# Cross attention with its weighted sums one step later, and FP4 weights loaded in the stage before

## The chip, the core and the metric

The kernel runs on one core of a Trainium2 chip. TensorE does matrix products and transposes into PSUM, VectorE and ScalarE work on what comes out, GpSimd (POOL) does a few small things, and SyncE issues DMAs. The engines run side by side, each in the order of its own program, and wait for each other on semaphores. The metric is the device time of one execution in microseconds; the median of several runs counts.

## What is computed

Four layers, each with an attention and a feed-forward part, on x of 8 x 256 x 256 with a context of the same shape. The change touches the first three parts:

```
x = x + tanh(g_xattn[0]) * fast_attention(layernorm(x), ctx, ctx)    # softmax over channels
x = x + tanh(g_ffn[0])   * fp4_ffn(layernorm(x), w_gate, w_up, w_down)
x = x + tanh(g_xattn[1]) * cross_attention(layernorm(x), ctx, Wq, Wk, Wv, Wo, bo)
...
def fp4_linear(x, w):      # FP4 in blocks of 16 along the last dimension
    return einsum('bsk,nk->bsn', fp4(x), fp4(w))
h = silu(fp4_linear(x, w_gate)) * fp4_linear(x, w_up)      # 704 wide
return fp4_linear(h, w_down)
...
sim = einsum('bihd,bjhd->bhij', q, k) * scale              # 16 heads of 64
out = einsum('bhij,bjhd->bihd', softmax(sim), v)
return out.reshape(b, n, h * d) @ Wo + bo
```

Five more parts follow (mixture of experts, local attention, an integer feed-forward, a scan, a ternary feed-forward). Their code is not touched.

## The kernel before

The stages run one after the other with a barrier between them. Every tile is 128 rows; x has 16 tiles, two per batch. All engine programs are written out by hand, so the order of the code is the order on each engine.

**Key/value units.** The keys and values of cross attention depend on the context alone. Their products are cut into 64 units (8 per batch) and put as filler beside other work, in the three stages ahead of cross attention: `kv.make` on TensorE (L354 and L359), `kv.keep` on ScalarE (L378, a copy out of PSUM), `kv.store` on SyncE. `KV_FAST` = 9 units go with the fast attention, `KV_WEIGHTS` = 15 with the FP4 weights, the other 40 with the FP4 feed-forward. Batch 0's stay on the core; the others go to memory and come back in cross attention.

**Fast attention.** SyncE loads x and context batch by batch (L450, L451), and between them the three projection weights (`kv.load`).

**FP4 weights.** At the stage's start SyncE loads the three weights into `nat` and `down_in` (L734 to L737), GpSimd pads them, and VectorE quantizes them: a chain of some ten instructions per weight (class `Fp4`), with one step, `find_above`, on ScalarE (L673). VectorE runs through gate, up and down interleaved. ScalarE's list holds key/value copies ahead of the `find_above` steps. TensorE does key/value units and then turns the weights (L805), which ScalarE copies (L826).

**FP4 feed-forward.** For each tile t TensorE does: `turn_x(t + 1)`, `gate_up(t + 1)`, a unit at "a", `turn_h(t)` with a unit at "b" in its middle, `down(t)`, a unit at "c". Units stand at a, b and c in odd tiles and at a and b in even ones, and at a and c ahead of tile 0. ScalarE copies turned x (L953), applies SiLU and copies turned h. VectorE quantizes x two tiles ahead and h. The first two x tiles are quantized at the stage's start.

**Cross attention.** 64 steps, one per batch and pair of heads, written as one `walk` that every engine follows with its own functions. In step g come scores(g + 1), a slot for other work, turn(g - 1), another slot, weigh(g - 1). On TensorE, scores are L1198, turn is eight transposes of the normalised weights (L1210), weigh the weighted sums (L1223). On VectorE, scores are four row maxima (L1317), turn a copy of one half of the turned weights, `eT` (L1339), and weigh is `normalise(g + 1)` (L1325, L1330) and then the copy of the weighted sums, `aoT` (L1347). ScalarE does exponentials and copies the other half of `eT`. `eT`, the sums' PSUM banks and the turned banks are two each. The slots, 16 per batch, hold the next batch's transposes of x (slot 0, L1168) and its four query projections (3, 5, 8, 10; L1178), and the two output projections of the batch before (2 and 6; L1186), with the next norm at 9.

Of the kernel before, what the change touches and what calls it, by code (L numbers as in the profile page):

```python
# [12 lines left out]
P = 128  # L13
# [381 lines left out]
KV_WEIGHTS = 15  # L395
# [22 lines left out]
def stage_fast_attention(nc, core, ins):  # L418
# [4 lines left out]
    with ExitStack() as ctx:  # L423
# [269 lines left out]

def stage_fp4_ffn(nc, core, ins):
# [6 lines left out]
    with ExitStack() as outer:  # L701
# [3 lines left out]
        offset = sto.sb("offset", [P, 1])  # L705
        with ExitStack() as ctx:
            st = Stage(nc, ctx, "f4p")
            nat = st.sb("nat", [P, 2, FT, D])
            down_in = st.sb("down_in", [P, 2, FF])
# [5 lines left out]
            padded, w_in = st.sem("padded"), [st.sem(f"w_in{j}") for j in range(4)]  # L715
# [15 lines left out]
            @block.sync  # L731
            def _(sp):
                for w, name in enumerate(("L0_ffn_w_gate", "L0_ffn_w_up")):
                    sp.dma_start(nat[:, w, 0:FT - 1, :], ins[name][0:FULL, :].rearrange("(r p) k -> p r k", p=P)  # L734
                                 ).then_inc(w_in[w], 16)
                    sp.dma_start(nat[0:FF - FULL, w, FT - 1, :], ins[name][FULL:FF, :]).then_inc(w_in[w], 16)
                sp.dma_start(down_in[:, :, :], ins["L0_ffn_w_down"].rearrange("(r p) k -> p r k", p=P)  # L737
                             ).then_inc(w_in[2], 16)
                for u in range(KV_FAST, KV_FAST + KV_WEIGHTS):
                    kv.store(sp, u)  # L740

            @block.vector
            def _(dve):
# [38 lines left out]
                        [P, 2, FF // 16, 16]), ALU.mult).then_inc(quantd.ready, 1)  # L782

# [9 lines left out]
            def _(pe):  # L793
# [23 lines left out]
            def _(act):  # L817
# [14 lines left out]
                quant[1].find_above(act, 0, offset[:, :])  # L832
                keep(9, 10)
                copy(0, 2)
                quantd.find_above(act, 0, offset[:, :])
                copy(2, 4)
                keep(10, 12)
                copy(4, 8)
                keep(12, 15)
                copy(8, len(parts))  # L840

        with ExitStack() as ctx:
            st = Stage(nc, ctx, "f4")
            norm = Norm(core, st)
            quant, quanth = Fp4(nc, st, "q", D), Fp4(nc, st, "qh", FF)
            xq = st.sb("xq", [P, 2, D])
# [32 lines left out]
            def _(pe):  # L879
# [3 lines left out]

                pe.wait_ge(padded, 1)
# [46 lines left out]

                make(-1, "a")
                turn_x(0, 0)
                gate_up(0, 0)
                make(-1, "c")
                for t in range(TILES):
                    if t + 1 < TILES:
                        turn_x(t + 1, (t + 1) % 2)
# [3 lines left out]
                    down(t, t % 2)  # L942
                    make(t, "c")

            @block.scalar
            def _(act):
# [29 lines left out]

                keep(-1, "a")
                quant.find_above(act, 0, offset[:, :])
                copy_x(0, 0)
                quant.find_above(act, 1, offset[:, :])  # L980
                silu(0, 0)
                keep(-1, "c")
                quant.find_above(act, 2, offset[:, :])
                quanth.find_above(act, 0, offset[:, :])
                for t in range(TILES):
                    if t + 1 < TILES:
                        copy_x(t + 1, (t + 1) % 2)
# [5 lines left out]
                    if t + 1 < TILES:  # L993
                        quanth.find_above(act, t + 1, offset[:, :])
                    keep(t, "c")

            @block.vector
            def _(dve):
# [14 lines left out]
                for n in range(2):  # L1013
                    quant.find_max(dve, n, core.xn[:, n, :])
                    quant.find_scale(dve, n)
                    quant.invert(dve, n)
                    quant.shrink(dve, n)
                    quant.divide(dve, n, core.xn[:, n, :])
                    quant.find_binade(dve, n)
                    quant.round_up(dve, n)  # L1020
                    quant.round_down(dve, n)
                    quant.multiply(dve, n, xq[:, n, :])
# [50 lines left out]
def stage_cross_attention(nc, core, ins):  # L1073
# [10 lines left out]
    with ExitStack() as ctx:  # L1084
# [24 lines left out]
        def walk(scores, fill, turn, weigh):  # L1109
# [5 lines left out]
            def between(b, slot):  # L1115
# [5 lines left out]
                if b >= 1:  # L1121
                    if slot in (2, 6):
                        fill(b - 1, "o", slot // 4)
                    elif slot == 9:
# [3 lines left out]
            for g in range(ALL_PAIRS + 1):  # L1128
# [5 lines left out]
                if g >= 1:  # L1134
# [3 lines left out]
                if g >= 1:  # L1138
                    weigh(g - 1)
# [147 lines left out]
        def _(dve):  # L1287
# [1983 lines left out]
def build(nc, ins, out):  # L3271
    with ExitStack() as ctx:
# [8 lines left out]
        with ExitStack() as early:  # L3281
            core.kv = KeysValues(nc, core, ins, early)
            for f in FIRST:
                f(nc, core, ins)
# [16 lines left out]
FIRST = [stage_fast_attention, stage_fp4_ffn, stage_cross_attention]  # L3301
# [26 lines left out]
```

## Time and profile before

| | us |
|---|---|
| median of 3 runs | 2288.92 (2286.91 to 2290.08) |
| the profiled execution | 2290.26, its span 2288.5 |
| TensorE busy | 1876.3 (82% of the span) |
| VectorE busy | 1305.1 (57%) |
| ScalarE busy | 827.7 (36%) |

The shares are averages over stages that differ. The span's first 62 us are the fast attention, the next 43 the FP4 weights, then come the FP4 feed-forward to 348 and cross attention to about 741. A stage is read from its timeline: which engine waits there, and for what. In the rows, the idle time ahead of an instruction stands in brackets, with what ended it. Matrix products in f32 show as two rows' worth of instructions each, so a group of four stands as x8.

### The profile page before, as it was taken

The page shows a single profiled execution, that of the slowest core. Times are in us where ns is not written, and L with a number is a line of the kernel's source. Part 1 is how long each engine was busy: PE and PEld are TensorE (multiplying, and loading weights), DVE is VectorE, ACT ScalarE, POOL GpSimd, SP SyncE. Part 2 cuts the span into 40 slices and gives each one's busy share as a digit, 9 for nine tenths or more (in the row PEclk, how much of TensorE's full clock was granted, in tenths as well). Part 3 has the DMA queues.
Part 4 walks back from the last instruction along what each step waited for, and adds up shares of the span by engine and source line. Part 5 has one row for each costly group of instructions (what it writes and reads, how often), then busy time and mean ns, then how long its engine had stood idle before and what let it go on. Part 6 is the DMA issues. An engine that isn't in the chain of part 4 may idle for free. (4 is left out here: it accounts for less than half of the span.)

```text
span 2288.5 us, 39670 instructions
## 1 busy us (share of the span) xinstructions
PE 1876.3 (82%) x13712; PEld 1516.7 (66%) x13713; DVE 1305.1 (57%) x4699; ACT 827.7 (36%) x2239; POOL 265.6 (12%) x435
## 2 busy tenths in 40 slices
PE   8789997888886999999999959949608879999255
PEld 6456665566655999999999848835307757777123
DVE  7667665666776221111111525784585379999766
ACT  3333334544543111111111117833575134444255
POOL 2011112000000050000000733400002300000210
PEclk9899998999999999999999978978858979999588
DMA  3311111111100822222220211110000311111101
GB/s 129 116 37 47 47 51 63 40 72 38 38 38 1 280 79 78 78 80 79 79 78 23 77 59 55 38 43 0 0 0 0 112 40 32 43 37 21 55 1 37
DMA packets 104573, 126.99 MB, mean 55 GB/s; under 512 B 31840, under 2 KB 83560, under 8 KB 102632
## 3 DMA queue, kind: packets, MB, share of 16 engines
q1 hardware_dynamic: 93272, 109.35, 14.3%
q0 software_dynamic: 3072, 8.39, 1.2%
q10 hardware_dynamic: 8080, 7.35, 1.0%
q8 instruction: 83, 1.36, 0.3%
q14 instruction: 66, 0.54, 0.1%
HBM read 86.39 MB, written 34.54 MB: 53 GB/s over the span
## 5 line engine op out<-in xcount | busy, mean ns | idle before, releaser
L1655 DVE TENSOR_TENSOR me_h<-me_sg,me_ps_u 128x512 f32<-128x512 f32 x106 | 72.5, 687 | 278.5 <-PE me_ps_u L1497 278.5
L1618 ACT ACTIVATE me_sg<-me_ps_g 128x512 f32<-128x512 f32 x106 | 63.3, 597 | 372.5 <-PE me_ps_g L1497 372.5
L1258 ACT ACTIVATE ca_e<-ca_scored,ca_neg_max 128x256 f32<-128x256 f32 x256 | 127.2, 499 | 138.6 <-DVE ca_neg_max L1317 138.6
L1497 PE MATMUL me_ps_g<-me_x_turned,me_w 128*128 128x128 f32 x1184 | 144.5, 276 | 0.5 <-ACT me_x_turned L1622 0.5
L1497 PE MATMUL me_ps_u<-me_x_turned,me_w 128*128 128x128 f32 x1184 | 144.3, 275 | 0.0
L1497 PEld LDWEIGHTS me_ps_g<-me_x_turned,me_w 128*128 128x128 f32 x1184 | 140.7, 192 | 3.0 <-issue 1.4
L1504 PE MATMUL me_ps_y<-me_w,me_h 128*128 128x256 f32 x592 | 140.1, 380 | 0.0
L1497 PEld LDWEIGHTS me_ps_u<-me_x_turned,me_w 128*128 128x128 f32 x1184 | 138.2, 192 | 0.0
L1317 DVE CUSTOM_DVE_ANT_0 ca_scored<-ca_main,ca_mask_add 128x256 f32<-128x256 f32 x256 | 93.2, 421 | 45.0 <-PE ca_main L1198 45.0
L2769 ACT ACTIVATE sc_y_all<-ss_v 128x16 f32<-128x16 f32 x256 | 60.9, 238 | 159.4 <-DVE ss_v L2832 159.3
L1504 PEld LDWEIGHTS me_ps_y<-me_w,me_h 128*128 128x128 f32 x592 | 107.0, 191 | 11.3
L2917 PE MATMUL ss_idle<-ident 128*128 128x128 f32 x648 | 90.6, 287 | 0.0
L2801 DVE SCALAR_TENSOR_TENSOR ss_left<-ss_nq,ss_v 128x16 f32<-128x16 f32 x446 | 90.5, 203 | 0.1
L2315 PE MATMUL ig_ps<-if_wT,ig_xT 128*128 128x384 f32 x256 | 86.5, 493 | 0.0
L2531 PE MATMUL id_ps_h<-ident,id_h 128*128 128x128 f32 x96 | 14.5, 292 | 87.0 <-DVE id_h L2554 87.0
L2917 PEld LDWEIGHTS ss_idle<-ident 128*128 128x128 f32 x648 | 79.9, 196 | 6.5 <-issue 3.4
L2032 ACT ACTIVATE la_e<-la_scores,la_mx 128x128 f32<-128x128 f32 x256 | 70.5, 419 | 32.4 <-DVE la_mx L2074 32.4
L1812 POOL DMA_INDIRECT me_rows<-moe_y_list,me_slot x32 | 31.3, 980 | 419.0 <-DVE carrier L81 410.8
L1674 DVE COPY me_y<-me_ps_y 128x256 f32<-128x256 f32 x37 | 15.7, 425 | 108.0 <-PE me_ps_y L1504 108.0
L1330 DVE TENSOR_SCALAR ca_e<-ca_e,ca_rsums 128x256 f32<-128x256 f32 x256 | 75.7, 360 | 2.2
L2531 PEld LDWEIGHTS id_ps_h<-ident,id_h 128*128 128x128 f32 x96 | 12.3, 151 | 89.4 <-DVE id_h L2554 87.0
L1210 PE MATMUL ca_turned<-ident,ca_e 128*128 128x128 f32 x512 | 68.0, 276 | 2.3 <-DVE ca_e L1330 2.3
(434 smaller groups left out, 4462.4 us busy)
## 6 DMA issues: line engine op xcount, KB each, us to landing
me_w<-in_L_ffn_w_e SPq DMA_DIRECT2D x24, 1024.0 KB, 8.9
ss_gb<-scan_g_band SPq DMA_DIRECT2D x15, 512.0 KB, 3.7
ca_k_list<-kv_out SPq DMA_DIRECT2D x28, 256.0 KB, 2.4
ca_v_list<-kv_out SPq DMA_DIRECT2D x28, 256.0 KB, 2.4
moe_x_list<-me_zeros SPq DMA_DIRECT2D x1, 5248.0 KB, 21.5
me_x_tile<-moe_x_list SPq DMA_DIRECT2D x38, 128.0 KB, 2.0
moe_y_list<-me_y ACTq DMA_DIRECT2D x37, 128.0 KB, 1.7
ca_kT<-ca_k_list SPq DMA_DIRECT2D x4, 1024.0 KB, 5.7
```

Of the source, the lines that this page charges most:

```text
L1210: last = nc.tensor.transpose(ps[:, jt * S + it * P:jt * S + (it + 1) * P], e[:, g % 3, e_, it, jt * P:(jt + 1) * P], core.ident[:, :])
L1258: nc.scalar.activation(e[:, g % 3, e_, it, :], scored[:, g % 2, e_, it, :], ACT.Exp, scale=-1.0, bias=neg_max[:, g % 2, n:n + 1], accum_ou ...
L1317: last = nc.vector.tensor_tensor_reduce(scored[:, g % 2, e_, it, :], ps[:, it * S:(it + 1) * S], mask_add[:, b, :], -1.0, -NEG, ALU.add, A ...
L1330: last = nc.vector.tensor_scalar(e[:, g % 3, e_, it, :], e[:, g % 3, e_, it, :], rsums[:, par, n:n + 1], None, ALU.mult)
L1497: last = nc.tensor.matmul(ps[:, j * P:(j + 1) * P], w[:, n, kt, f:f + P], x[:, kt, :], start=(kt == 0), stop=(kt == KD - 1))
L1504: last = nc.tensor.matmul(ps_y[:, 0:D], h[:, c, j, :], w[:, f, :], start=(f == 0), stop=(f == FT - 1))
L1618: nc.scalar.activation(sg[:, c, :], ps_g[c][:, :], ACT.Silu).then_inc(done, 1)
L1655: nc.vector.tensor_tensor(h[:, c, :, :].rearrange("p j n -> p (j n)"), sg[:, c, :], ps_u[c][:, :], ALU.mult).then_inc(done[c], 1)
L2032: last = nc.scalar.activation(e[:, n % 2, r, j, :], scores.ps[r][:, j * P:(j + 1) * P], ACT.Exp, bias=mx[:, n % 2, r, j:j + 1])
L2315: last = nc.tensor.matmul(ps[2 * w + c][:, 0:HALF], xT[:, par, kt, :], wT[:, w, kt, c * HALF:(c + 1) * HALF], start=(kt == 0), stop=(kt == ...
L2801: return nc.vector.scalar_tensor_tensor(out, nq[:, t % 2, :].unsqueeze(2).broadcast_to([P, C, n]), 1.0, src, ALU.add, ALU.mult)
L2917: nc.tensor.matmul(idle[:, 0:P], core.ident[:, :], core.ident[:, :], start=True, stop=True)
```

## The change

- Cross attention: weigh(g - 1) in step g becomes weigh(g - 2), with one more step at the end. On VectorE `normalise(g + 1)` moves from weigh to turn. The output projections go to slots 6 and 9, the norm to 11.
- The three FP4 weights get tiles of their own that live through both stages, and SyncE issues their loads in the fast attention, behind x and context. The key weights' load goes from behind batch 2 to behind batch 3, the value weights' from behind 4 to behind 5, the query weights' to the end.
- 12 units instead of 15 in the weights stage, 43 in the feed-forward: at b and c in every fourth tile, at a, b and c in the others.
- The first two x tiles are quantized at the end of the weights stage.
- In the feed-forward, `turn_x(t + 2)` and its copy stand between `down(t)` and the unit at "c".

```diff
-KV_WEIGHTS = 15
+KV_WEIGHTS = 12
...
-                if b in (2, 4, 6):
-                    kv.load(sp, b // 2 - 1)
+                if b in (3, 5):
+                    kv.load(sp, b // 4)
+            core.fp4_weights.load(sp)
+            kv.load(sp, 2)
...
+class Fp4Weights:
...
+        self.nat = st.sb("nat", [P, 2, -(-self.ff // P), D])
+        self.down_in = st.sb("down_in", [P, 2, self.ff])
...
+                for n in range(2):
+                    quant_x.find_max(dve, n, core.xn[:, n, :])
...
+                    quant_x.multiply(dve, n, xq[:, n, :])
...
-                make(0, 10)
+                make(0, 9)
                 turn(0, 4)
+                make(9, 10)
+                turn(4, 8)
                 make(10, 12)
-                turn(4, 8)
-                make(12, 15)
                 turn(8, len(parts))
...
-                    if unit < kv.ALL and where in ("ac" if t < 0 else "abc" if t % 2 else "ab"):
+                    if unit < kv.ALL and where in ("ac" if t < 0 else "abc" if t % 4 else "bc"):
...
+                turn_x(0, 0)
                 make(-1, "a")
-                turn_x(0, 0)
                 gate_up(0, 0)
+                turn_x(1, 1)
                 make(-1, "c")
+                pe.wait_ge(padded, 1)
                 for t in range(TILES):
                     if t + 1 < TILES:
-                        turn_x(t + 1, (t + 1) % 2)
                         gate_up(t + 1, (t + 1) % 2)
                     make(t, "a")
                     turn_h(t, t % 2)
                     down(t, t % 2)
+                    if t + 2 < TILES:
+                        turn_x(t + 2, t % 2)
                     make(t, "c")
...
-            for g in range(ALL_PAIRS + 1):
+            for g in range(ALL_PAIRS + 2):
...
-                if g >= 1:
-                    weigh(g - 1)
+                if g >= 2:
+                    weigh(g - 2)
...
+                if g + 1 < ALL_PAIRS:
+                    normalise(g + 1)
 
             def weigh(g):
                 b, p = divmod(g, PAIRS)
-                if g + 1 < ALL_PAIRS:
-                    normalise(g + 1)
                 dve.wait_ge(av_done, g + 1)
```

The order on three engines, of the kernel before and of the changed one.

TensorE at the start of cross attention, from the first turn on (turn into `ca_turned`, query projection from `kv_wq`, weighted sums into `ca_av`, scores from `kv_kT`), before:

```order
L1210 MATMUL ca_turned<-ident,ca_e 128x128 x8
L1178 MATMUL ca_main<-ca_xT,kv_wq 128x256 x4
L1223 MATMUL ca_av<-ca_eT,kv_v 64x256 x4
L1198 MATMUL ca_main<-kv_kT,ca_qT 128x256 x4
L1210 MATMUL ca_turned<-ident,ca_e 128x128 x8
L1178 MATMUL ca_main<-ca_xT,kv_wq 128x256 x4
L1223 MATMUL ca_av<-ca_eT,kv_v 64x256 x4
```

and with the change:

```order
L1228 MATMUL ca_turned<-ident,ca_e 128x128 x8
L1196 MATMUL ca_main<-ca_xT,kv_wq 128x256 x4
L1216 MATMUL ca_main<-kv_kT,ca_qT 128x256 x4
L1228 MATMUL ca_turned<-ident,ca_e 128x128 x8
L1196 MATMUL ca_main<-ca_xT,kv_wq 128x256 x4
L1241 MATMUL ca_av<-ca_eT,kv_v 64x256 x4
```

The first weighted sums stand behind the second turn instead of the first, and so on in every step.

TensorE in a tile of the FP4 feed-forward with three units (`f_ps_h` turned h, `f_ps_o` down product, `f_kv_ps` unit, `f_ps_x` turned x, `f_ps_g` the next tile's gate product), before:

```order
L914 MATMUL f_ps_h<-ident,f_hq 128x128 x3
L927 MATMUL f_ps_o<-f4w_wdT,f_hT 128x256 x6
L359 MATMUL f_kv_ps<-kv_wv,kv_cT 128x512 x2
L891 MATMUL f_ps_x<-ident,f_xq 128x128 x2
L902 MATMUL f_ps_g<-f4w_wT,f_xT 128x352 x2
```

and with the change:

```order
L939 MATMUL f_ps_h<-ident,f_hq 128x128 x3
L952 MATMUL f_ps_o<-f4w_wdT,f_hT 128x256 x6
L916 MATMUL f_ps_x<-ident,f4w_xq 128x128 x2
L354 MATMUL f_kv_ps<-kv_cT,kv_wk 128x256 x4
L927 MATMUL f_ps_g<-f4w_wT,f_xT 128x352 x2
```

The turn of x has moved ahead of the unit.

ScalarE in the weights stage (`kv_out` copies of units, `f4p_q_above` and `f4p_qd_above` the `find_above` steps of gate, up and down, `f4w_wT` and `f4w_wdT` copies of turned weights), before:

```order
L378 ACTIVATE kv_out<-f4p_kv_ps 128x512 x6
L673 ACTIVATE f4p_q_above<-f4p_q_binade,f4w_offset 128x1536
L378 ACTIVATE kv_out<-f4p_kv_ps 128x512 x3
L673 ACTIVATE f4p_q_above<-f4p_q_binade,f4w_offset 128x1536
L378 ACTIVATE kv_out<-f4p_kv_ps 128x512
L826 ACTIVATE f4w_wT<-f4p_ps 128x384 x2
L673 ACTIVATE f4p_qd_above<-f4p_qd_binade,f4w_offset 128x1408
```

and with the change:

```order
L378 ACTIVATE kv_out<-f4p_kv_ps 128x512 x6
L675 ACTIVATE f4p_q_above<-f4p_q_binade,f4w_offset 128x1536
L378 ACTIVATE kv_out<-f4p_kv_ps 128x512 x3
L675 ACTIVATE f4p_q_above<-f4p_q_binade,f4w_offset 128x1536
L854 ACTIVATE f4w_wT<-f4p_ps 128x384 x4
L675 ACTIVATE f4p_qd_above<-f4p_qd_binade,f4w_offset 128x1408
L378 ACTIVATE kv_out<-f4p_kv_ps 128x512
```

Up to the second `find_above` nothing moves; behind it a unit's copy changes place with the copies of turned weights.

## Rows read from the trace of the kernel before

**Rows 1.** Busy time by stretches, cross attention: stretch, length, busy by engine, clock, DMA.

```profile
370.00:730.00 360.00, 298.10 (x1970) 216.48 (x1971) 252.26 (x998) 178.41 (x589) 11.76 (x30) 1.00 0.10 36
```

**Rows 2.** Timeline of TensorE, cross attention: start, duration, line, what, [idle before].

```profile
492.84 1.14 PE L1198 MATMUL ca_main<-ca_kT,ca_qT 64*128 64x256 f32 x8
...
496.60 1.08 PE L1223 MATMUL ca_av<-ca_eT,kv_v 128*64 128x256 f32 x8 [1.60 <-DVE ca_eT L1339]
497.61 1.14 PE L1198 MATMUL ca_main<-ca_kT,ca_qT 64*128 64x256 f32 x8
...
502.87 1.14 PE L1198 MATMUL ca_main<-ca_kT,ca_qT 64*128 64x256 f32 x8
...
511.20 1.14 PE L1198 MATMUL ca_main<-ca_kT,ca_qT 64*128 64x256 f32 x8
...
513.20 1.89 PE L1178 MATMUL ca_main<-ca_xT,kv_wq 128*128 128x256 f32 x8
...
516.03 1.14 PE L1198 MATMUL ca_main<-ca_kT,ca_qT 64*128 64x256 f32 x8
...
523.70 1.14 PE L1198 MATMUL ca_main<-ca_kT,ca_qT 64*128 64x256 f32 x8
...
529.38 1.14 PE L1198 MATMUL ca_main<-ca_kT,ca_qT 64*128 64x256 f32 x8
```

**Rows 3.** Timeline of VectorE in the plain step of rows 2.

```profile
494.12 0.42 DVE L1317 CUSTOM_DVE_ANT_0 ca_scored<-ca_main,ca_mask_add 128x256 f32<-128x256 f32 x1 [0.74 <-PE ca_main L1198]
...
495.50 0.69 DVE L1339 COPY ca_eT<-ca_turned 128x512 f32<-128x512 f32 x1
...
497.72 0.42 DVE L1347 COPY ca_aoT<-ca_av 128x256 f32<-128x256 f32 x1 [0.28 <-PE ca_av L1223]
```

**Rows 4.** Timeline of TensorE, FP4 feed-forward: tile 1, and gate product 15.

```profile
140.34 1.45 PE L902 MATMUL f_ps_g<-f4w_wT,f_xT 128*128 128x352 f32 x4 [0.47 <-ACT f_xT L953]
...
145.17 1.88 PE L359 MATMUL f_kv_ps<-kv_wv,kv_cT 128*128 128x512 f32 x4
146.89 0.49 PE L914 MATMUL f_ps_h<-ident,f_hq 128*128 128x128 f32 x3
147.83 1.96 PE L359 MATMUL f_kv_ps<-kv_wv,kv_cT 128*128 128x512 f32 x4 [0.45 <-ACT kv_out L378]
...
155.38 1.45 PE L902 MATMUL f_ps_g<-f4w_wT,f_xT 128*128 128x352 f32 x4 [0.74 <-ACT f_xT L953]
...
324.21 1.45 PE L902 MATMUL f_ps_g<-f4w_wT,f_xT 128*128 128x352 f32 x4 [0.74 <-ACT f_xT L953]
```

**Rows 5.** Timeline of TensorE, start of the FP4 feed-forward.

```profile
106.12 3.50 PE L354 MATMUL f_kv_ps<-kv_cT,kv_wk 128*128 128x256 f32 x8 [1.43 <-POOL f_hq L1063]
...
119.31 1.89 PE L354 MATMUL f_kv_ps<-kv_cT,kv_wk 128*128 128x256 f32 x8
...
125.56 2.06 PE L902 MATMUL f_ps_g<-f4w_wT,f_xT 128*128 128x352 f32 x4 [4.14 <-ACT f_xT L953]
```

**Rows 6.** Timeline of VectorE there: x tile 1 from first to last, h of tile 0.

```profile
111.93 0.41 DVE L644 TENSOR_REDUCE f_q_amax<-x_norm 128x16 f32<-128x256 f32 x1
...
115.33 0.42 DVE L690 TENSOR_TENSOR f_xq<-f_q_down,f_q_scale 128x256 f32<-128x256 f32 x1
...
127.57 0.89 DVE L690 TENSOR_TENSOR f_hq<-f_qh_down,f_qh_scale 128x704 f32<-128x704 f32 x1
```

**Rows 7.** Timeline of VectorE, FP4 weights: first, first rounding, last.

```profile
68.21 3.58 DVE L644 TENSOR_REDUCE f4p_q_amax<-f4p_nat 128x96 f32<-128x1536 f32 x2 [6.22 <-DMA f4p_nat<-in_L_ffn_w_gate]
...
80.10 1.75 DVE L678 SCALAR_TENSOR_TENSOR f4p_q_binade<-f4p_q_above,f4p_q_a 128x1536 f32<-128x1536 f32 x1
...
96.76 1.62 DVE L778 TENSOR_TENSOR f4p_natdq<-f4p_qd_above,f4p_qd_scale 128x1408 f32<-128x1408 f32 x1
```

**Rows 8.** Timeline of ScalarE, FP4 weights: the first rounding step.

```profile
77.65 1.57 ACT L673 ACTIVATE f4p_q_above<-f4p_q_binade,f4w_offset 128x1536 f32<-128x1536 f32 x1 [0.18 <-DVE f4p_q_binade L668]
```

**Rows 9.** DMA issues of the first 110 us: the key weights' (KB, us to landing).

```profile
kv_wk<-in_L_xattn_Wk SPq DMA_DIRECT2D x1, 1024.0 KB, 8.1
```

More of the change, by code:

```diff
@@ L691, in multiply, with __init__, load @@
                                      ALU.mult).then_inc(self.ready, 1)
+class Fp4Weights:
+    def __init__(self, nc, ins, ctx):
+        self.ins = ins
+        self.ff = ins["L0_ffn_w_gate"].shape[0]
+        st = Stage(nc, ctx, "f4n")
+        self.nat = st.sb("nat", [P, 2, -(-self.ff // P), D])
+        self.down_in = st.sb("down_in", [P, 2, self.ff])
+        self.w_in = [st.sem(f"w_in{j}") for j in range(3)]
+    def load(self, sp):
+        rows, full = self.ff // P, self.ff // P * P
+        for w, name in enumerate(("L0_ffn_w_gate", "L0_ffn_w_up")):
+            sp.dma_start(self.nat[:, w, 0:rows, :], self.ins[name][0:full, :].rearrange("(r p) k -> p r k", p=P)
+                         ).then_inc(self.w_in[w], 16)
+            sp.dma_start(self.nat[0:self.ff - full, w, rows, :], self.ins[name][full:self.ff, :]
+                         ).then_inc(self.w_in[w], 16)
+        sp.dma_start(self.down_in[:, :, :], self.ins["L0_ffn_w_down"].rearrange("(r p) k -> p r k", p=P)
+                     ).then_inc(self.w_in[2], 16)
 def stage_fp4_ffn(nc, core, ins):
@@ L714, in stage_fp4_ffn @@
             kv_ps = [st.ps(f"kv_ps{j}", [P, 512]) for j in range(2)]
-            padded, w_in = st.sem("padded"), [st.sem(f"w_in{j}") for j in range(4)]
+            padded = st.sem("padded")
             filled, copied = st.sem("filled"), st.sem("copied")
@@ L732, in _ @@
             def _(sp):
[L733 to L738, printed above, removed]
                 for u in range(KV_FAST, KV_FAST + KV_WEIGHTS):
@@ L782, in _ @@
                         [P, 2, FF // 16, 16]), ALU.mult).then_inc(quantd.ready, 1)
+                for n in range(2):
+                    quant_x.find_max(dve, n, core.xn[:, n, :])
+                    quant_x.find_scale(dve, n)
+                    quant_x.invert(dve, n)
+                    quant_x.shrink(dve, n)
+                    quant_x.divide(dve, n, core.xn[:, n, :])
+                    quant_x.find_binade(dve, n)
+                    quant_x.round_up(dve, n)
+                    quant_x.round_down(dve, n)
+                    quant_x.multiply(dve, n, xq[:, n, :])
             @block.gpsimd
@@ L832, in _ @@
                 quant[1].find_above(act, 0, offset[:, :])
+                copy(0, 4)
+                quantd.find_above(act, 0, offset[:, :])
                 keep(9, 10)
-                copy(0, 2)
-                quantd.find_above(act, 0, offset[:, :])
-                copy(2, 4)
+                copy(4, 8)
                 keep(10, 12)
-                copy(4, 8)
-                keep(12, 15)
+                quant_x.find_above(act, 0, offset[:, :])
                 copy(8, len(parts))
+                quant_x.find_above(act, 1, offset[:, :])
         with ExitStack() as ctx:
@@ L975, in keep @@
                         kv.keep(act, units[t, where], kv_ps)
+                copy_x(0, 0)
                 keep(-1, "a")
-                quant.find_above(act, 0, offset[:, :])
-                copy_x(0, 0)
-                quant.find_above(act, 1, offset[:, :])
                 silu(0, 0)
+                copy_x(1, 1)
                 keep(-1, "c")
@@ L994, in _ @@
                         quanth.find_above(act, t + 1, offset[:, :])
+                    if t + 2 < TILES:
+                        copy_x(t + 2, t % 2)
                     keep(t, "c")
@@ L1010, in x_free @@
                     return (x_ps, t - 1) if t >= 2 else None
[L1013 to L1022, printed above, removed]
                 for t in range(TILES):
@@ L1121, in between @@
                 if b >= 1:
-                    if slot in (2, 6):
-                        fill(b - 1, "o", slot // 4)
-                    elif slot == 9:
+                    if slot in (6, 9):
+                        fill(b - 1, "o", slot // 9)
+                    elif slot == 11:
                         fill(b - 1, "n", 0)
             scores(0)
-            for g in range(ALL_PAIRS + 1):
+            for g in range(ALL_PAIRS + 2):
                 b, s = divmod(g, PAIRS)
@@ L1133, in walk @@
                     between(b, 2 * s)
-                if g >= 1:
+                if 1 <= g <= ALL_PAIRS:
                     turn(g - 1)
@@ L3282, in build @@
             core.kv = KeysValues(nc, core, ins, early)
-            for f in FIRST:
-                f(nc, core, ins)
+            with ExitStack() as fp4:
+                core.fp4_weights = Fp4Weights(nc, ins, fp4)
+                stage_fast_attention(nc, core, ins)
+                stage_fp4_ffn(nc, core, ins)
+            stage_cross_attention(nc, core, ins)
         for f in REST:
```

11 lines of the change are left out of this document (3 added, 8 removed).

## The prediction

> **What bounds the kernel now.** I read the busy time by stretches first, then the timelines of TensorE and VectorE in the stages that the diff touches. In 360 us of cross attention TensorE is busy for 298.10, VectorE for 252.26 and ScalarE for 178.41, at a granted clock of 1.00, which is 2.4 GHz [rows 1]: no engine is full, so the order of waits sets the pace. [rows 2] show it on TensorE. A plain step (no projection beside it) runs from the scores at 492.84 to the next at 497.61, 4.77 us, and 1.60 of it is idle ahead of the weighted sums, which wait for VectorE's copy of the turned weights. [rows 3] show why: VectorE begins that copy at 495.50, straight behind the four maxima that it began at 494.12, then normalises the next pair, and waits itself for 0.28 (for those weighted sums) and 0.74 (for the next scores). Each of the two engines waits for the other in every step.
>
> In the FP4 feed-forward stage TensorE is the bound, with small holes: 0.47 or 0.74 us ahead of each tile's gate product, for the copy of turned x, and 0.45 ahead of the second key/value unit [rows 4]. At its start stand larger ones, 1.43 and 4.14 us [rows 5]. In the weights stage ahead of it VectorE sits idle for 6.22 us until the gate weights land [rows 7]. From the experts' stage on the code is the same, and I carry its time over unchanged.
>
> **Cross attention: the weighted sums one step later.** The work is the same; only its order changes. In step g TensorE now does scores(g+1), turn(g-1), weigh(g-2). The copies that weigh(g-2) reads were made a step before, so the wait of 1.60, and the shorter one in steps with a projection ahead of the turn, lose their cause. What is late next? For TensorE a plain step is 4.83 - 1.82 = 3.01 us: a step with a query projection between turn and weighted sums has no wait and takes 4.83 (511.20 to 516.03); the projection is 1.82 of it (513.20 to 516.03 less 1.01 for the sums, 496.60 to 497.61) [rows 2]. For VectorE it is 494.12 to 497.72 without the 0.28 of idle, 3.32, and the copy of the weighted sums, 0.42 by itself, some 0.34 when the next instruction follows on (four maxima start within 1.38): 3.66 [rows 3]. VectorE's chain does not have to wait for TensorE in it: scores(g+1) start once weigh(g-3) is through, by my count 0.6 us before VectorE gets to them, and the turn needs 0.9 us from the normalised weights to its copy, while VectorE has 1.7 us of other work (copy and maxima) in between. So plain steps, and the one with the x transposes, become VectorE's at 3.66; steps with a projection stay TensorE's.
>
> Per batch of 8 steps, before [rows 2]: x step 5.26 (497.61 to 502.87), output and query projection 8.33, query behind the turn 4.83, output alone 7.67, two steps with the query ahead of the turn 5.68 each (523.70 to 529.38), two plain 4.77 each: 46.99. After, with the output projections moved to slots 6 and 9: three steps at 3.66; two queries behind the turn, 4.83 each; an output alone, 8.33 - 1.82 = 6.51; a query and an output, 8.33; one query ahead of the turn without its wait, 4.83. Sum 40.3, so 6.7 less; the first batch (no output projections) and the last (no queries) gain by the same plain steps. Times 8: 53.6 us. The residual of the second output now stands between the normalising and the copy on VectorE, in a step where TensorE has 8.33 us of work, so it costs nothing; without that cover it is 1.1 us a batch. The extra step at the end holds one group of weighted sums that before stood a step earlier: no cost. SyncE's loads of the next batch's keys and values wait for the weighted sums, now a step later, and still have six steps, some 30 us.
>
> **FP4 weights and first x tiles.** The loads move to SyncE's queue of the first stage, behind x and context. On SyncE their five issues stand ahead of that stage's one key/value store, which waits for its unit at the stage's end anyway. Ahead of the key weights now stand 512 KB more: those weights and the 1536 KB ahead of them landed 8.1 us after issue [rows 9], which makes 1.6 us for the 512 KB, and no wait of TensorE for them shows before. The bound is 0 to 2, and I take 0; without the slack in front of the first key product it is the 1.6. VectorE can then start behind the pad, some 4 of its 6.22 us of idle time earlier [rows 7]. But ScalarE's order is not changed: its first rounding step stands behind six key/value copies, was free only 0.18 us before 77.65, and takes 1.57 [rows 8]. So VectorE's next step starts at 77.47 + 1.57 = 79.0 where it started at 80.10 [rows 7]: 1.1 us of the 4 survive. Its chain of weights ended at 96.76 + 1.62 = 98.4, now 97.3; two x tiles of 3.8 us each (111.93 to 115.75) follow [rows 6], to 104.9. TensorE, with three key/value units fewer, is done before. So the stage ends where it did, and the gain is that the next one no longer begins with x.
>
> There TensorE begins at about 105.7 with a turn of x (0.4), a key/value unit at the low clock (3.5, as at 106.12 [rows 5]), and a gate and up product at 4.83 (140.34 to 145.17 [rows 4]): it ends at 114.4, before at 119.31. GpSimd's pad of h, for which TensorE waited 1.43 at the start [rows 5], is now needed only at tile 0's turn of h, long after. VectorE's h followed by 9.15 (127.57 + 0.89 less 119.31 [rows 5, 6]): 123.6. The rest of tile 0 is what follows 146.89 in a tile, 8.49 less its two waits of 0.45 and 0.74 [rows 4]: 7.3, so gate product 2 starts at 130.9 instead of 140.34, 9.5 earlier. From there to gate product 15 it was 183.87 for 13 tiles: seven with three key/value units at 15.04 and six with two at 13.1. Now x is turned ahead of the last unit, whose 1.72 hides its copy: ten tiles at 15.04 - 0.74 = 14.3, three with two units at 14.3 - 1.72 - 0.45 = 12.1, together 179.4, 4.5 less. That holds the three units moved in from the weights stage. Sum 14.0.
>
> **Sum.** 53.6 + 14.0 = 67.6 us. The profiled execution's 2290.26 becomes 2222.7; it stands 1.3 above the median of 2288.92, so the median should be 2221.
>
> **Rivals.** First, VectorE keeps waiting for scores: if the 0.74 and 0.28 stay in its step, a plain step is 4.68 and three of them a batch give back 3.1, 24 us in all: 2245. For it: scores still stand behind weighted sums on TensorE. Against: those no longer wait. Second, buffers. The row at 496.60 shows a wait for data: the copy that ends it began with no idle time of VectorE ahead of it, and was only queued [rows 2, 3]. If instead the two eT buffers and two turned banks were what the step lacks, moving the sums would bring nothing, since their number stays: only the 14.0 is left, 2275. The Trainium skill, Perfetto Trace Analysis, section Optimization Strategy, has a rule that speaks for this: the same gap repeating on the engine that should be full can mean that buffers ran out. By that rule the time would be those 2275; the trace speaks for data. Third, on the other side, the clock. At 106.12 a unit takes 3.50 us, twice its 1.72, after a pause [rows 4, 5]. TensorE has 8 x 3.01 + 4 x 1.82 + 2 x 3.50 + 0.49 = 38.9 us of work in a batch; at the low level that is 77.8 instead of the 40.3, 37.5 more, and from 1.8 batches of 8 on the whole gain is gone. Three would give 2221 + 112 = 2333, slower than before. Against it: its pauses shrink from 1.60 to 0.65 a step, and the clock stands at 1.00 now. Fourth, ScalarE's order doesn't hold the weights: the other 2.9 of the 4, 2218, inside the range.
>
> **How the numbers follow.** Forecast as summed, 0.79; VectorE still waiting, 0.11; buffers, 0.05; clock, 0.03; and 0.02 that both gains are hidden somewhere I don't see and nothing moves. The forecast's own range: VectorE's step between 3.5 and 4.1 (24 steps, -4 to +11), key weights 0 to 2 late, weights stage up to 2.9 better, a later clock rise at the FP4 start up to 2: 2212 to 2238. Up to 2242 it takes in part of the first rival, with 0.82 or so inside. A change under 0.2% (4.6 us) can't be told from none here. Faster 0.95, same 0.02, slower 0.03.
>
> **What would show it.** In the new profile: no wait for the eT copy ahead of the weighted sums; VectorE without a hole in plain steps, which take 3.6 to 3.8; batches of about 40.3; VectorE in the weights stage starting some 4 us earlier and then standing idle for nearly 3 ahead of its first rounding, until 79; no wait for x ahead of gate products. Wrong it would be with a new wait on VectorE ahead of the maxima in plain steps, or with the low clock inside cross attention.

## The result and the profile after

| | us |
|---|---|
| before, median of 8 runs | 2288.23 (2285.12 to 2291.77) |
| after, median of 8 runs | 2227.01 (2222.05 to 2228.28) |
| ratio after / before | 0.9729, 95% interval 0.9718 to 0.9739 |
| profiled execution of after | 2225.84, its span 2223.8 |

The change takes 61.2 us off. Forecast were 2221, in a range of 2212 to 2242; the gain came out 6.4 smaller than its 67.6.

**Cross attention.** The busy time by stretches, changed kernel:

```profile
370.00:655.00 285.00, 276.52 (x1844) 198.72 (x1842) 227.75 (x935) 164.50 (x549) 10.36 (x28) 1.00 0.12 45
```

TensorE is busy for 97% of this stretch, where it was busy for 83% before [rows 1], at the same clock of 1.00. Its timeline over one batch, scores by scores, changed kernel:

```profile
456.20 1.14 PE L1216 MATMUL ca_main<-kv_kT,ca_qT 64*128 64x256 f32 x8
...
459.31 1.14 PE L1216 MATMUL ca_main<-ca_kT,ca_qT 64*128 64x256 f32 x8
461.09 1.09 PE L1228 MATMUL ca_turned<-ident,ca_e 128*128 128x128 f32 x8 [0.65 <-DVE ca_e L1348]
462.11 1.08 PE L1241 MATMUL ca_av<-ca_eT,kv_v 128*64 128x256 f32 x8
463.12 1.13 PE L1216 MATMUL ca_main<-ca_kT,ca_qT 64*128 64x256 f32 x8
...
466.70 1.13 PE L1216 MATMUL ca_main<-ca_kT,ca_qT 64*128 64x256 f32 x8
468.23 1.09 PE L1228 MATMUL ca_turned<-ident,ca_e 128*128 128x128 f32 x8 [0.40 <-DVE ca_e L1348]
...
472.00 1.13 PE L1216 MATMUL ca_main<-ca_kT,ca_qT 64*128 64x256 f32 x8
...
476.83 1.13 PE L1216 MATMUL ca_main<-ca_kT,ca_qT 64*128 64x256 f32 x8
...
483.43 1.14 PE L1216 MATMUL ca_main<-ca_kT,ca_qT 64*128 64x256 f32 x8
...
491.76 1.13 PE L1216 MATMUL ca_main<-ca_kT,ca_qT 64*128 64x256 f32 x8
...
496.64 1.13 PE L1216 MATMUL ca_main<-ca_kT,ca_qT 64*128 64x256 f32 x8
```

The weighted sums (462.11) follow the turn at once; the 1.60 of [rows 2] is gone. What is left are 0.65 and 0.40 ahead of turns, for the normalised weights. Summed over the five equal batches of the trace, TensorE waited 36.5 us in 30 places ahead of weighted sums before, and nowhere now; the waits ahead of turns, 5.2 us in 10 places, are new. A batch takes 496.64 - 456.20 = 40.44 us where it took 46.99. VectorE in the steps from 463.12 on:

```profile
464.85 0.42 DVE L1335 CUSTOM_DVE_ANT_0 ca_scored<-ca_main,ca_mask_add 128x256 f32<-128x256 f32 x1
...
466.22 0.69 DVE L1357 COPY ca_eT<-ca_turned 128x512 f32<-128x512 f32 x1
466.83 0.17 DVE L1343 RECIPROCAL ca_rsums<-ca_sums 128x4 f32<-128x4 f32 x1
467.03 1.14 DVE L1348 TENSOR_SCALAR ca_e<-ca_e,ca_rsums 128x256 f32<-128x256 f32 x4
468.09 0.42 DVE L1365 COPY ca_aoT<-ca_av 128x256 f32<-128x256 f32 x1
468.42 0.42 DVE L1335 CUSTOM_DVE_ANT_0 ca_scored<-ca_main,ca_mask_add 128x256 f32<-128x256 f32 x1
...
473.27 0.42 DVE L1335 CUSTOM_DVE_ANT_0 ca_scored<-ca_main,ca_mask_add 128x256 f32<-128x256 f32 x1 [0.73 <-PE ca_main L1216]
```

From maxima to maxima it is 468.42 - 464.85 = 3.57 without a hole: the 0.28 and 0.74 of [rows 3] are gone here. VectorE's order (copy of the turned weights, normalising, copy of the weighted sums, maxima) is the one it had in a plain step before; what it waits for is not. The 0.73 at 473.27 stands in a query step, where TensorE sets the pace and VectorE may wait.

**FP4 stages.** VectorE in the weights stage, changed kernel (first, first rounding, last of the weights, last of x tile 1):

```profile
64.02 3.42 DVE L646 TENSOR_REDUCE f4p_q_amax<-f4n_nat 128x96 f32<-128x1536 f32 x2 [2.31 <-POOL f4w_offset L818]
...
78.75 1.76 DVE L680 SCALAR_TENSOR_TENSOR f4p_q_binade<-f4p_q_above,f4p_q_a 128x1536 f32<-128x1536 f32 x1 [2.91 <-ACT f4p_q_above L675]
...
95.41 1.63 DVE L796 TENSOR_TENSOR f4p_natdq<-f4p_qd_above,f4p_qd_scale 128x1408 f32<-128x1408 f32 x1
...
104.09 0.43 DVE L692 TENSOR_TENSOR f4w_xq<-f4w_q_down,f4w_q_scale 128x256 f32<-128x256 f32 x1
```

It starts 4.2 us earlier than in [rows 7], then stands idle for 2.91 behind ScalarE, and its first rounding comes only 1.35 earlier than the 80.10 of [rows 7]. TensorE at the start of the feed-forward and in one tile later on, changed kernel:

```profile
105.30 0.66 PE L916 MATMUL f_ps_x<-ident,f4w_xq 128*128 128x128 f32 x2 [3.82 <-PEq L95]
105.75 3.52 PE L359 MATMUL f_kv_ps<-kv_wv,kv_cT 128*128 128x512 f32 x4
...
123.05 0.90 PE L939 MATMUL f_ps_h<-ident,f_hq 128*128 128x128 f32 x3 [2.38 <-DVE f_hq L692]
123.74 3.06 PE L359 MATMUL f_kv_ps<-kv_wv,kv_cT 128*128 128x512 f32 x4
...
131.50 1.35 PE L927 MATMUL f_ps_g<-f4w_wT,f_xT 128*128 128x352 f32 x4
...
159.62 1.35 PE L927 MATMUL f_ps_g<-f4w_wT,f_xT 128*128 128x352 f32 x4
...
171.73 0.38 PE L916 MATMUL f_ps_x<-ident,f4w_xq 128*128 128x128 f32 x2
171.95 1.89 PE L354 MATMUL f_kv_ps<-kv_cT,kv_wk 128*128 128x256 f32 x8
173.68 1.35 PE L927 MATMUL f_ps_g<-f4w_wT,f_xT 128*128 128x352 f32 x4
...
185.34 1.35 PE L927 MATMUL f_ps_g<-f4w_wT,f_xT 128*128 128x352 f32 x4
...
307.02 1.35 PE L927 MATMUL f_ps_g<-f4w_wT,f_xT 128*128 128x352 f32 x4
```

No gate product waits for x any more. Gate product 2 starts at 131.50 (before 140.34 [rows 4]), and to gate product 15 it is 175.52 (before 183.87): tiles with three units take 14.06, with two 11.66.

**Where the time went.** Stage lengths, each from TensorE's first instruction in a stage to its first in the next, worked out from the timelines of the profiled executions; the experiments below stand in it too:

| kernel | feed-forward begins | feed-forward | cross att. | experts | local att. | scan |
|---|---|---|---|---|---|---|
| before | 106.1 | 242.8 | 394.9 | 615.0 | 171.3 | 279.3 |
| after | 105.3 | 227.1 | 345.4 | 615.3 | 167.2 | 283.4 |
| attention alone | 108.0 | 242.9 | 342.8 | 615.6 | 167.1 | 279.5 |
| FP4 alone | 107.3 | 227.6 | 397.2 | 615.3 | 167.1 | 283.6 |
| slots alone | 107.0 | 243.1 | 389.7 | 620.2 | 167.0 | 279.5 |
| three buffers | 107.0 | 243.0 | 395.2 | 615.3 | 171.8 | 279.3 |
| loads alone | 104.0 | 241.9 | 394.8 | 615.5 | 171.7 | 279.4 |
| turn of x alone | 106.6 | 230.1 | 397.7 | 615.5 | 170.8 | 279.8 |
| sums on ScalarE | 105.4 | 227.1 | 339.4 | 615.3 | 172.0 | 283.2 |
| rounding first | 103.9 | 223.8 | 345.0 | 615.5 | 167.1 | 283.3 |
| both of these | 102.6 | 223.9 | 339.2 | 614.9 | 167.8 | 283.2 |
| pushed later | 105.6 | 240.1 | 342.6 | 615.4 | 169.7 | 279.9 |
| kept busy | 105.1 | 225.4 | 339.6 | 615.2 | 174.4 | 280.3 |

Cross attention starts 16.5 us earlier than before, the experts' stage 66.0. Behind that the code is the same, but its lengths are not: local attention is 4.1 shorter, the scan 4.1 longer, the whole 1.3 longer, and the span shrinks by 64.7 in these two executions.

### The profile page after: what moved, and what is told of

Read it like the earlier page. It is cut to its first block and busy times, and to the rows that moved or that the text cites. A ratio compares the mean times of both kernels' runs of the same rounds, so it can differ in the third digit from the quotient of the medians.

```text
span 2223.8 us, 39696 instructions
## 1 busy us (share of the span) xinstructions
PE 1874.3 (84%) x13712; PEld 1514.1 (68%) x13713; DVE 1296.7 (58%) x4699; ACT 827.8 (37%) x2239; POOL 265.6 (12%) x435
## 5 line engine op out<-in xcount | busy, mean ns | idle before, releaser
L1276 ACT ACTIVATE ca_e<-ca_scored,ca_neg_max 128x256 f32<-128x256 f32 x256 | 127.2, 499 | 108.0 <-DVE ca_neg_max L1335 108.0
L1692 DVE COPY me_y<-me_ps_y 128x256 f32<-128x256 f32 x37 | 15.7, 425 | 108.0 <-PE me_ps_y L1522 108.0
L1228 PEld LDWEIGHTS ca_turned<-ident,ca_e 128*128 128x128 f32 x512 | 57.8, 143 | 29.5 <-DVE ca_e L1348 21.8
```

The costliest lines, as they stand in the source:

```text
L1228: last = nc.tensor.transpose(ps[:, jt * S + it * P:jt * S + (it + 1) * P], e[:, g % 3, e_, it, jt * P:(jt + 1) * P], core.ident[:, :])
L1276: nc.scalar.activation(e[:, g % 3, e_, it, :], scored[:, g % 2, e_, it, :], ACT.Exp, scale=-1.0, bias=neg_max[:, g % 2, n:n + 1], accum_ou ...
```

## Experiments

**Halves.** The first took the cross-attention part of the diff alone, the second all but it.

> The kernel before with the cross-attention part of the change alone (weighted sums a step later, normalising with the turn, output projections in slots 6, 9 and the norm in 11). The theory that the weighted sums waited for VectorE's copy of the turned weights: batches of 40.4 us instead of 46.99, and the stage 49 to 54 us shorter, so 2234 to 2240. The rival that part of this came only with the FP4 stages (less work, another start of the stage): a smaller gain, 2245 or more.

> The changed kernel with the cross attention of before, so the FP4 part of the change alone. The theory: cross attention starts 14 to 17 us earlier and keeps its length, 2271 to 2275. The rival that the two parts share a gain, so that their sum is more than both together: under 2268.

Measured: 2236.13, ratio 0.9752 (0.9733 to 0.9772), and 2279.98, ratio 0.9948 (0.9930 to 0.9966). The attention part gives 2290.45 x 0.0248 = 57 us by the ratio, 54 by the medians and 52.1 by the stage's length (394.9 to 342.8), with batches of 40.43. The FP4 part gives 12 (8 to 16), where 14 to 17 were expected. Its cross attention does start 14 us earlier (334.9 instead of 348.9, behind a first stage that was 0.7 longer in this execution), but cross attention takes 397.2, which is 2.3 longer with unchanged code, and the scan is 4.3 longer. The two parts don't share a gain: on top of either, the other one takes as much off its own stage (51.8 and 52.1; 15.2 and 15.8).

**The output projections' slots.**

```diff
-                    if slot in (2, 6):
-                        fill(b - 1, "o", slot // 4)
-                    elif slot == 9:
+                    if slot in (6, 9):
+                        fill(b - 1, "o", slot // 9)
+                    elif slot == 11:
```

> The kernel before with the output projections in slots 6 and 9 and the norm in 11, and the weighted sums where they were. The theory of the wait for data: the wait of 1.60 ahead of the weighted sums stays in the plain steps, and the time stays within 0.2%, 2284 to 2292. The rival that it is the place of the output projections that the gain comes from, since they stand apart from the query projections now: 2250 or less.

Measured: 2286.11, ratio 0.9982 (0.9969 to 0.9994). The wait stays in the plain steps. But the stage is 5.2 us shorter: a batch takes 46.22 instead of 46.99, since the second output shares its step with a query that stood ahead of a turn. So the slots alone give a little, not the rival's 40. The order of the weighted sums was not run without the slots; 52.1 less 5.2 leaves it some 47, if the two add. In this run's profile the experts' stage, whose code is the same, took 620.2 instead of 615.0. TensorE with the slots alone:

```profile
491.67 1.08 PE L1223 MATMUL ca_av<-ca_eT,kv_v 128*64 128x256 f32 x8 [1.60 <-DVE ca_eT L1339]
```

**Buffers.**

```diff
-        eT = st.sb("eT", [P, 2, 2, 2, S])
+        eT = st.sb("eT", [P, 3, 2, 2, S])
...
-                if g >= 2:
-                    dve.wait_ge(av_done, g - 1)
-                nc.vector.tensor_copy(eT[:, g % 2, 0, :, :].rearrange("p j s -> p (j s)"), ps[:, :]
+                if g >= 3:
+                    dve.wait_ge(av_done, g - 2)
+                nc.vector.tensor_copy(eT[:, g % 3, 0, :, :].rearrange("p j s -> p (j s)"), ps[:, :]
```

> The kernel before with three buffers of eT instead of two, and the waits of VectorE and ScalarE for a free one a step looser. The theory of the wait for data: nothing changes, the 1.60 ahead of the weighted sums stays, 2284 to 2292. The rival that the step lacked buffers: the wait shrinks and with it the batch, by 0.5 to 1.6 us a step, 25 to 60 us in all, 2230 to 2263.

Measured: 2289.66, ratio 0.9988 (0.9975 to 1.0002). TensorE with three buffers:

```profile
498.03 1.08 PE L1223 MATMUL ca_av<-ca_eT,kv_v 128*64 128x256 f32 x8 [1.60 <-DVE ca_eT L1339]
```

The wait is the same 1.60. The Trainium skill, Perfetto Trace Analysis, section Optimization Strategy, says that a gap that keeps repeating on the engine that should be full can mean too few buffers. Here the gap repeats in every plain step, and a third `eT` buffer does nothing for it. The numbers of the turned and sums' banks were not changed in any run; with two of each, as before, the attention part alone takes the gap away, so their number was not what made it. It was the order.

**The FP4 part in pieces.** The earlier loads alone (the diff's lines of `load_batches` and `Fp4Weights`), and the turn of x alone:

```diff
+                turn_x(1, 1)
                 make(-1, "c")
...
-                        turn_x(t + 1, (t + 1) % 2)
                         gate_up(t + 1, (t + 1) % 2)
...
                     down(t, t % 2)
+                    if t + 2 < TILES:
+                        turn_x(t + 2, t % 2)
```

> The kernel before with the earlier loads of the FP4 weights alone (and the projection weights' loads where the change puts them). The theory that ScalarE's order lets 1.1 of the 4 us through: VectorE's first instruction 4 us earlier, its idle time moved to the first rounding, the weights stage 1.1 shorter, 2286.5 to 2289 with the kernel before at 2289. The rival that the loads' whole gain arrives: 2285. The rival on the other side, that the 512 KB more ahead of the key weights hold the first stage: its end up to 1.6 later, 2290 to 2291.

> The kernel before with the turn of x two tiles ahead, behind the down product, alone. The theory: no wait for x ahead of the gate products; tiles with three units 14.1 instead of 15.04, with two 12.4 instead of 13.1, so 10 to 12 us over the stage, 2277 to 2280. The rival that only tiles with a unit behind the turn gain (its copy hidden by the unit) and the others wait as before: 7 tiles of 0.74 to 0.98, 5 to 7 us, 2282 to 2284. The rival that TensorE now waits for VectorE's quantized x: no gain, 2287 or more.

Measured: 2286.82, ratio 0.9988 (0.9976 to 1.0000), and 2279.42, ratio 0.9949 (0.9935 to 0.9964). VectorE with the loads alone:

```profile
64.28 3.41 DVE L646 TENSOR_REDUCE f4p_q_amax<-f4n_nat 128x96 f32<-128x1536 f32 x2 [2.31 <-POOL f4w_offset L807]
...
79.14 1.76 DVE L680 SCALAR_TENSOR_TENSOR f4p_q_binade<-f4p_q_above,f4p_q_a 128x1536 f32<-128x1536 f32 x1 [3.04 <-ACT f4p_q_above L675]
...
95.81 1.62 DVE L795 TENSOR_TENSOR f4p_natdq<-f4p_qd_above,f4p_qd_scale 128x1408 f32<-128x1408 f32 x1
```

Of the 3.93 us of its earlier start, 0.95 is left at the end of its chain (95.81, before 96.76). The stage got 2.1 shorter. The rest is TensorE's clock: in this execution the unit behind the first turns of weights ran at its high level (2.4 GHz) and took 1.89, where it took 2.86, mostly at the low one (1.2 GHz), in the kernel before. The change doesn't aim at that. TensorE with the turn of x alone (gate products 1, 2 and 3, what stands ahead of each):

```profile
120.11 0.38 PE L891 MATMUL f_ps_x<-ident,f_xq 128*128 128x128 f32 x2
120.32 1.89 PE L354 MATMUL f_kv_ps<-kv_cT,kv_wk 128*128 128x256 f32 x8
122.05 1.35 PE L902 MATMUL f_ps_g<-f4w_wT,f_xT 128*128 128x352 f32 x4
...
135.21 1.45 PE L902 MATMUL f_ps_g<-f4w_wT,f_xT 128*128 128x352 f32 x4 [0.47 <-ACT f_xT L955]
...
147.63 1.88 PE L359 MATMUL f_kv_ps<-kv_wv,kv_cT 128*128 128x512 f32 x4
149.35 1.35 PE L902 MATMUL f_ps_g<-f4w_wT,f_xT 128*128 128x352 f32 x4
```

The stage is 12.7 shorter, but not by the theory's way. Gate products without a unit ahead still wait 0.47, as the first rival had it; two tiles took 28.12 before (140.34 to 168.46) and 27.11 now (135.21 to 162.32), so seven such pairs give 7. The other 5.6 are the start: gate product 2 stands 28.6 us behind the stage's first instruction instead of 34.2, because x tile 1 is turned ahead of a unit and the 4.14 of [rows 5] goes. So 2279.42 lies in the theory's range by luck. The early quantizing of x and the three units moved in from the weights stage were not run by themselves.

**Taking away what is late next.** The copy of the weighted sums to ScalarE; ScalarE's rounding steps ahead of two copies; and both.

```diff
             def weigh(g):
-                pass
+                b, p = divmod(g, PAIRS)
+                act.wait_ge(av_done, g + 1)
+                nc.scalar.activation(aoT[:, b % 2, p, :], ps_av[g % 2][:, 0:S], ACT.Copy).then_inc(ao_ready, 1)
```

```diff
-                keep(0, 6)
+                keep(0, 4)
                 quant[0].find_above(act, 0, offset[:, :])
-                keep(6, 9)
+                keep(4, 7)
                 quant[1].find_above(act, 0, offset[:, :])
+                keep(7, 9)
```

> The changed kernel with the copy of the weighted sums (0.42 us, some 0.34 when the next instruction follows on) moved from VectorE to ScalarE. The theory that plain steps are VectorE's now: three steps a batch get shorter by up to 0.34 and the first query step loses its 0.40, about 1.0 a batch and 8 in all, 2217 to 2221, with batches of 39.4. The rival that the round trip from a turn to the next normalised weights sets the step and not VectorE's sum of work: no change, 2225 to 2229. The rival that ScalarE, which then waits for the weighted sums ahead of its exponentials, gets late: slower, over 2231.

> The changed kernel with ScalarE's first two rounding steps of the FP4 weights two key/value copies earlier in its order. The theory that ScalarE's order holds VectorE's chain: the 2.91 us of idle time ahead of VectorE's first rounding goes, the weights stage ends 2.5 to 3 earlier, 2223 to 2225. The rival that TensorE (the pause ahead of its first turn of weights, and the low clock behind it) or the next stage takes it back: 2226 to 2229.

> Both of these changes together. If they add: 10 to 11 us less than the changed kernel, 2215 to 2218. If the clock of the later stages moves with their start, the sum is off by up to 5 either way.

Measured: 2221.57, ratio 0.9700 (0.9687 to 0.9714); 2220.70, ratio 0.9694 (0.9677 to 0.9711); 2214.82, ratio 0.9676 (0.9663 to 0.9689). All three intervals lie below that of the change (0.9718 to 0.9739); the last is the fastest here, 12 us below the change by the medians. With the sums on ScalarE a batch takes 39.76 instead of 40.42, where 39.4 was expected: VectorE's work did hold the plain steps, but not alone. The stage is 5.9 shorter, not 8, because one turn per batch still waits 0.42 for the normalised weights:

```profile
460.10 1.09 PE L1228 MATMUL ca_turned<-ident,ca_e 128*128 128x128 f32 x8 [0.42 <-DVE ca_e L1350]
```

Rounding first gave more than the 2 to 4 us expected of it. VectorE and TensorE there:

```profile
76.70 1.76 DVE L680 SCALAR_TENSOR_TENSOR f4p_q_binade<-f4p_q_above,f4p_q_a 128x1536 f32<-128x1536 f32 x1
```

```profile
121.55 0.55 PE L940 MATMUL f_ps_h<-ident,f_hq 128*128 128x128 f32 x3 [2.38 <-DVE f_hq L692]
121.93 1.88 PE L359 MATMUL f_kv_ps<-kv_wv,kv_cT 128*128 128x512 f32 x4
```

VectorE's idle time is gone, and the weights stage is 2.4 shorter (38.9, against 41.3). The feed-forward is 3.3 shorter as well: behind the same wait of 2.38 the unit takes 1.88 and not the 3.06 of the changed kernel. The last down product takes 2.76 and not 4.44. Those two stretches, 3 us together, were not at the low level in this execution; the change to ScalarE's order didn't aim at them.

**Why unchanged code takes longer.** 172 more transposes at the end of the feed-forward push everything behind it back; the last run adds 43 to the fastest kernel, in TensorE's pauses at two stage ends, 20 behind the last turn of weights and 23 behind the last down product.

```diff
+                pe.wait_ge(xT_ready, TILES)
+                for n in range(172):
+                    nc.tensor.transpose(ps_x[:, 0:P], core.ident[:, :], core.ident[:, :])
```

> The changed kernel with 172 more transposes on TensorE at the end of the FP4 feed-forward (some 20 us, their result is not read), so that cross attention and all behind it start 17 to 20 us later, about where they started with the cross-attention part alone. In the kernels with the FP4 part, cross attention is 2.4 us longer and the scan 4 to 6 longer than in the kernel with the cross-attention part alone. The theory that these lengths go with the time at which a stage starts, by the clock that it is granted then: cross attention 342 to 344 to the experts' first product instead of 345.4, the scan 274 to 276 instead of 279.6, and the time 2236 to 2240. The rival that they go with the code (where tiles and queues lie): both lengths stay, and the time is 2243 to 2247.

> The kernel with both changes (weighted sums copied by ScalarE, rounding first), and TensorE kept busy at two stage ends, by 20 transposes behind the last turn of weights and 23 behind the last down product (2 to 2.6 us each, beside VectorE's last work; their results are not read). The theory that the low clock at the start of cross attention goes with TensorE's pause ahead of it (4.18 us): its first queries take 8.6 instead of 9.84 and its first turn 1.09 instead of 1.97, so 2 to 2.5 us off the stage, and up to 1.7 off the first unit of the FP4 feed-forward: 2210 to 2213, against 2214.8 without the transposes. The theory that it goes with the time at which the stage starts: queries of 9.8 as before, 2214 to 2216. The rival that the transposes hold the stages' ends: slower, 2217 or more.

Measured: 2240.14, ratio 0.9786 (0.9771 to 0.9800), with cross attention starting 13.4 later than in the changed kernel; and 2218.30, ratio 0.9691 (0.9677 to 0.9704), 3.5 above the run without the 43, with intervals that overlap. In the profile of the first, the same code is back at the short lengths: cross attention 342.6, the scan 279.9 (the expectation ends the scan at TensorE's last instruction of it; its 279.6 is the table's 283.4). So these lengths don't belong to the code. That profile is of the fastest of its five runs, though, 5.9 below their median, and the median is 13.1 above the change's, the whole push: it doesn't give them back. The scan's first 36 us and the 35 behind them, in the changed kernel and then in the pushed one:

```profile
1770.10:1806.10 36.00, 28.89 (x149) 24.08 (x150) 26.07 (x191) 12.06 (x56) 0.00 (x0) 0.65 0.17 46
1806.10:1841.10 35.00, 32.56 (x232) 26.76 (x232) 34.41 (x257) 14.96 (x75) 0.00 (x0) 1.00 0.13 34
```

```profile
1780.80:1816.80 36.00, 27.48 (x164) 22.84 (x164) 27.90 (x208) 13.19 (x61) 0.00 (x0) 0.75 0.14 47
1816.80:1851.80 35.00, 32.62 (x233) 26.91 (x233) 34.40 (x257) 14.80 (x74) 0.00 (x0) 1.00 0.13 34
```

At the scan's start the changed kernel has a clock of 0.65 against 0.75, and gets through 191 instructions of VectorE where the pushed one does 208; behind that both do 257. The kept-busy run speaks against a simple cause. TensorE at the start of cross attention in the pushed kernel, and then in the kept-busy one:

```profile
345.74 0.63 PE L1189 MATMUL ca_main<-ident,x_norm 128*128 128x128 f32 x4 [1.62 <-PEq L95]
348.79 8.56 PE L1199 MATMUL ca_main<-ca_xT,kv_wq 128*128 128x256 f32 x32 [2.43 <-ACT ca_xT L1267]
```

```profile
321.88 4.44 PE L956 MATMUL f_ps_o<-f4w_wdT,f_hT 128*128 128x256 f32 x12
...
330.50 0.63 PE L1193 MATMUL ca_main<-ident,x_norm 128*128 128x128 f32 x4 [1.67 <-PEq L95]
333.56 10.13 PE L1203 MATMUL ca_main<-ca_xT,kv_wq 128*128 128x256 f32 x32 [2.43 <-ACT ca_xT L1271]
```

The pause ahead of the stage shrank from 4.18 to 1.67, and the queries still took 10.13 (9.84 without the transposes), where behind nearly the same pauses, 1.62 and 2.43, they took 8.56 when pushed later. So the pause alone doesn't set this. Nor does the time at which a stage starts: the scan began at 1768.6 here and took 280.3, at 1770.1 in the changed kernel and took 283.4. At the other place the first unit of the feed-forward did take 1.88 instead of 3.50, as expected of the pause, but the weights stage grew by 2.0 (40.2, against 38.2). The 20 transposes took 4.07 and held its end, as the last rival had it; against rounding first (38.9), whose turns of weights ran at the low level like the ones here, that is 1.3 of the 2.0. This profile is of the slowest of its five runs and that of both changes without transposes of the fastest of its own, so part of their difference is that of the executions. What sets the clock's fall stays open, and so does how much of these 2 to 4 us a stage is in the medians.

## Why the prediction came out as it did

The sum came out close partly because two errors offset each other: up to the experts' first product, cross attention gave 49.5 where 53.6 was forecast, and the FP4 stages 16.5 where it was 14.0.

**Cross attention, 53.6 forecast.** The mechanism held: a batch takes 40.44 where 40.3 was worked out. By steps: the three forecast to be VectorE's take 3.11, 3.81 and 3.58 (10.50, forecast 10.98), the two queries behind the turn 5.30 and 4.83 (forecast 4.83 each; the first pays a wait of 0.40), output alone 6.60, query and output 8.33, the query ahead of the turn 4.88. So the single steps were off, but not their sum: VectorE's three steps and the query step behind them take 15.80 together, forecast 15.81, as VectorE's lag is paid a step later. By itself the part is worth 52.1: with the attention part alone a batch gains 6.56 instead of 6.7, and the last two together 11.9. In the whole change the stage shrank by 49.5 only, since its start ran longer at the low level: up to its second turn of x it took 14.94 (13.64 with the attention part alone), and the first batch behind that 36.01 (34.85).

**Weights stage: forecast to end where it did.** It held, with VectorE idle for 2.91 until 78.75, and x tile 1 done at 104.5 (forecast 104.9). That ScalarE's order holds 2.9 of the 4 us is shown by the rounding-first run.

**Feed-forward start, 9.5.** Gate product 2 came 8.8 earlier, 0.6 later than forecast: h was 0.5 early (123.05), but the unit behind it ran largely at the low level, 3.06 where such a unit shows 1.88 [rows 4]. The prediction put this gain down to x being quantized a stage earlier; with the turn of x moved alone, 5.6 of it were there already.

**Tiles, 4.5.** This term was mis-sized: 8.4 came. A tile lost 0.98, not the 0.74 of the wait in brackets, since a wait costs more than its bracket: the two turns of x took 0.38 up to the wait, and take 0.22 with the unit right behind (171.73 to 171.95), and the first gate product took 1.45 [rows 4] and takes 1.35. And the two-unit tiles, with units at b and c, took 11.66 where 12.1 was worked out. At the stage's end 0.8 goes again: the pause ahead of cross attention is 4.19, and it was 3.38 before.

**"From the experts' stage on the code is the same, and I carry its time over unchanged."** This step failed in part. 66.0 of the 67.6 had arrived at the experts' first product; behind it the profile gives 1.3 back, with the scan 4.1 longer (as in four of the other six kernels with the whole FP4 part) and local attention 4.1 shorter (which also differs between kernels that share nearly all code: 172.0 with the sums on ScalarE, 167.2 here). The profiled execution of before also stood 2.0 above the median of its eight runs and that of after 1.2 below its own, and 64.4 less 3.2 are the 61.2.

**The rivals.** VectorE's wait for scores did not stay in plain steps; a third `eT` buffer changes nothing; the clock inside cross attention stayed at 1.00. ScalarE's order was a real cost, worth 2.4 of stage length where the prediction said 2.9, and 6 by the medians, with the clock's stretches in it.

## What to carry to other kernels

Where two engines wait for each other in every step, as here, a consumer moved one step later can take both waits away; the step then comes near the busier engine's sum of work, which can be added up beforehand from its rows. An earlier load is worth only what the next engine in the chain lets through: look for the instruction that is queued behind other work there. Price a removed wait with the slower start behind it, and leave a few us for the stages behind, whose clock at the start may change.

## What the runs showed of the hardware

Identical code took different lengths in the profiled executions: cross attention up to 2.9 us more or less, local attention 167.0 to 174.4, the experts 614.9 to 620.2, and the scan one of two, 279.3 to 280.3 or 283.2 to 283.6. In the scan the length goes with the granted clock of its first 36 us in all thirteen profiles: 0.75 or 0.76 in the eight short ones, 0.60 to 0.65 in the five long ones. The same waits are followed by the low level in one execution and not in another: behind idle times of 1.24 and 0.58 us the last down product took 4.44 in the changed kernel and 2.76 with rounding first, and behind one of 2.38 the unit took 3.06 and 1.88. The Trainium skill, TensorE: Matmul & The Clock Gate, section Part 1: The HAM clock gate (the "warmup" mystery), says that the gate keeps a time of its own, which doesn't begin with the kernel, so that one kernel can switch at other points from run to run. The two levels behind equal waits fit that; no run here could set where in that time a stage begins.
